# An eight-graph network layer: 0/1 products as pairs of 256-column matmuls in one region, an accumulator ring with gaps, and W layers begun inside the second convolution

## What was changed

C1, C3 and C4 no longer write high and low products side by side: each 512-column matmul becomes two of 256 columns with the same stationary tile, both accumulated in the same 256 columns. In C1 the high half carries two more columns of ones, so the counts B appear as column 256 of the accumulator. ScalarE and VectorE read the sum directly; the separate counting and the adding of halves go. The ring is laid out by places with four skipped ones, 72 in all, so that a group's predecessor in its bank is another than before. The first tile of W1 is issued ahead of the last of four C2 groups, C3 issues seven eighths of four tiles ahead of the wait for the last low half, and the mean and inverse deviation of the next graph's input are made on GpSimd in three operations on eight columns.

```diff
+X_STATS = (2, 5, 8, 8)
...
 def acc_order(NT, chunks, FT):
+    parts = [(c, f) for c in range(chunks) for f in range(FT)]
     order = [("Z", i) for i in range(NT)] + [("A", i) for i in range(NT)] + [("C1", i) for i in range(NT)]
-    order += [("C2", c * FT + f) for c in range(chunks) for f in range(FT)]
-    for i in range(NT + 2):
-        if i < NT:
-            order += [("W1x", i), ("W1", i)]
+    order += [("C2", n) for n in range(len(parts) - 1)]
+    for i in range(NT):
+        order += [("W1x", i), ("W1", i)]
+        if i == 0:
+            order.append(("C2", len(parts) - 1))
         if i >= 2:
             order.append(("W2", i - 2))
+    order += [("W2", NT - 2), ("W2", NT - 1)]
     order += [("C3", i) for i in range(NT)] + [("C4", i) for i in range(NT)]
-    return {key: n for n, key in enumerate(order)}
+    return order
+def acc_places(order):
+    skip_before = {("A", 4), ("C1", 6), ("C3", 6), ("C4", 4)}
+    places, n = {}, 0
+    for key in order:
+        if key in skip_before:
+            n += 1
+        places[key] = n
+        n += 1
+    while n % ACC_BANKS:
+        n += 1
+    return places, n
...
-        v_sb = tiles_sb[:, :, 0:2 * F].rearrange("p i (h f) -> p i h f", h=2)
+        v_hi = tiles_sb[:, :, 0:F]
+        v_hi1 = tiles_sb[:, :, 0:F + 2]
+        v_ones = tiles_sb[:, :, F:F + 2]
+        v_lo = tiles_sb[:, :, F + 2:2 * F + 2]
         uT = tiles_sb[:, :, :].rearrange("p i (h f n) -> p i h f n", h=3, f=FT)
         za = plain_sb[:, :, 0:F]
-        c0 = plain_sb[:, :, F:2 * F]
+        c0 = plain_sb[:, :, 2 * F:3 * F]
...
-            return acc_banks[NUM[key, i] % ACC_BANKS]
+            return acc_banks[PLACE[key, i] % ACC_BANKS]
...
         def bank_free(b, key, i):
-            n = NUM[key, i]
-            if n >= ACC_BANKS:
-                return (b + 1) * PER + (n - ACC_BANKS + 1)
-            last = max(m for m in range(PER) if m % ACC_BANKS == n)
-            return b * PER + (last + 1)
+            place, back = PLACE[key, i] - ACC_BANKS, 0
+            while True:
+                if place < 0:
+                    place, back = place + RING, back + 1
+                if place in AT:
+                    return (b + 1 - back) * PER + (NUM[AT[place]] + 1)
+                place -= ACC_BANKS
...
             def step(key, t, k):
-                lhs, rhs = (HT, g_sb) if key == "C4" else (H, v_sb)
-                last = nc.tensor.matmul(acc(key, t)[:, :], lhs[:, k, t * P:(t + 1) * P], rhs[:, k, :, :],
-                                        start=(k == 0), stop=(k == NT - 1))
+                lhs = (HT if key == "C4" else H)[:, k, t * P:(t + 1) * P]
+                if key == "C4":
+                    hi, lo = g_sb[:, k, 0, :], g_sb[:, k, 1, :]
+                else:
+                    hi, lo = (v_hi1 if key == "C1" else v_hi)[:, k, :], v_lo[:, k, :]
+                wide = F + 2 if key == "C1" else F
+                nc.tensor.matmul(acc(key, t)[:, 0:wide], lhs, hi, start=(k == 0), stop=False)
+                last = nc.tensor.matmul(acc(key, t)[:, 0:F], lhs, lo, start=False, stop=(k == NT - 1))
                 if k == NT - 1:
                     last.then_inc(acc_full, 1)
...
                     last = nc.tensor.matmul(tp_banks[0][:, F:2 * F], ones_sb[:, :], w2_sb[:, d, :],
                                             start=(d == 0), stop=(d == DT - 1))
                 last.then_inc(sums_full, 1)
+            def step_c2(b, n):
+                c, f = n // FT, n % FT
+                take_bank(b, "C2", n)
+                for k in range(NT):
+                    if n == 0:
+                        pe.wait_ge(acc_drained, drained(b, "C1", k))
+                    rhs = HT[:, k, c * 512:(c + 1) * 512]
+                    nc.tensor.matmul(acc("C2", n)[:, :], g_sb[:, k, 0, f * P:(f + 1) * P], rhs,
+                                     start=(k == 0), stop=False)
+                    last = nc.tensor.matmul(acc("C2", n)[:, :], g_sb[:, k, 1, f * P:(f + 1) * P], rhs,
+                                            start=False, stop=(k == NT - 1))
+                last.then_inc(acc_full, 1)
...
-                for c in range(CH):
-                    for f in range(FT):
...
+                for n in range(C2_LAST):
+                    step_c2(b, n)
                 if first:
                     sum_weights()
-                for i in range(NT):
-                    step_w1(b, i, first)
...
+                step_w1(b, 0, first)
+                step_c2(b, C2_LAST)
+                if first:
+                    pe.wait_ge(w2_ready, DT + 1)
+                for i in range(1, NT):
+                    step_w1(b, i, False)
+                    transpose_t(b, i - 1)
                     if i >= 2:
                         step_w2(b, i - 2)
                 step_w2(b, NT - 2)
                 transpose_t(b, NT - 1)
                 for t in range(2):
                     take_bank(b, "C3", t)
                     for k in range(NT - 2):
...
                             pe.wait_ge(y_split, b * (NT - 1) + (k + 1))
                         step("C3", t, k)
                 step_w2(b, NT - 1)
+                pe.wait_ge(y_split, b * (NT - 1) + (NT - 1))
                 for t in range(2):
-                    for k in range(NT - 2, NT):
-                        if t == 0:
...
+                    step("C3", t, NT - 2)
+                for t in range(2, 4):
+                    take_bank(b, "C3", t)
+                    for k in range(NT - 1):
                         step("C3", t, k)
-                for e in range(2, NT):
+                pe.wait_ge(last_split, b + 1)
+                for t in range(4):
+                    step("C3", t, NT - 1)
+                for e in range(4, NT):
                     take_bank(b, "C3", e)
                     for k in range(NT):
                         step("C3", e, k)
-                first_tiles(b, "C4", 3, NT - 2, g_ready, lambda k: g_tile(b, "C3", k))
+                first_tiles(b, "C4", 3, NT - 2, acc_drained, lambda k: drained(b, "C3", k))
...
-            def count(b, n, e, half):
-
...
+            def set_v_ones():
+                nc.scalar.activation(v_ones, ident_sb[:, 0:2 * NT].rearrange("p (i n) -> p i n", n=2), ACT.Copy,
+                                     scale=0.0, bias=1.0).then_inc(v_ones_set, 1)
             def make_g_hi(b, key, e):
-                act.wait_ge(acc_drained, drained(b, key, e))
-                nc.scalar.activation(g_sb[:, e, 0, :], sum_sb[:, e % 3, :], ACT.Copy).then_inc(g_hi_ready, 1)
+                act.wait_ge(acc_full, full(b, key, e))
+                if key == "C1":
+                    act.wait_ge(b_ready, tile(b, e))
+                nc.scalar.activation(g_sb[:, e, 0, :], acc(key, e)[:, 0:F], ACT.Copy,
+                                     scale=b_inv[:, e:e + 1]).then_inc(g_hi_ready, 1)
...
-                    if i >= NT // 2:
-
...
+                for e in range(NT):
...
+            def ln_x_all(b):
+                pool.wait_ge(x_moments, tile(b, NT - 1))
+                nc.gpsimd.tensor_tensor(x_mean[:, :], x_mv[:, :, 0], zero[:, :], ALU.add).then_inc(x_mean_ready, 1)
+                nc.gpsimd.tensor_tensor(ve[:, 0, :], x_mv[:, :, 1], eps[:, :], ALU.add).then_inc(x_ve, NT)
+                pool.wait_ge(x_ve, tile(b, NT - 1))
+                nc.gpsimd.tensor_tensor(rstd[:, 0, :], ve[:, 0, :], neg_half[:, :], ALU.pow).then_inc(x_rstd, NT)
...
-            def invert_counts(b):
-
...
+            def invert_count(b, e):
+                dve.wait_ge(acc_full, full(b, "C1", e))
+                nc.vector.tensor_scalar(cnt[:, e:e + 1], acc("C1", e)[:, F:F + 1], 1.0, None, ALU.max).then_inc(cnt_guarded, 1)
+                dve.wait_ge(cnt_guarded, tile(b, e))
+                nc.vector.reciprocal(b_inv[:, e:e + 1], cnt[:, e:e + 1]).then_inc(b_ready, 1)
             def make_g_lo(b, key, e):
                 dve.wait_ge(g_hi_ready, g_tile(b, key, e))
-                nc.vector.tensor_tensor(g_sb[:, e, 1, :], sum_sb[:, e % 3, :], g_sb[:, e, 0, :].bitcast(F32),
-                                        ALU.subtract).then_inc(g_ready, 1)
...
+                nc.vector.scalar_tensor_tensor(out=g_sb[:, e, 1, :], in0=acc(key, e)[:, 0:F], scalar=b_inv[:, e:e + 1],
+                                               in1=g_sb[:, e, 0, :].bitcast(F32), op0=ALU.mult,
+                                               op1=ALU.subtract).then_inc(acc_drained, 1)
...
-                invert_counts(b)
-                make_g(b, "C1")
-                invert_d(b)
+                for e in range(NT):
+                    invert_count(b, e)
+                    if e >= 1:
+                        make_g_lo(b, "C1", e - 1)
+                    if e == NT // 2:
+                        invert_d(b)
+                make_g_lo(b, "C1", NT - 1)
                 if first:
                     split_w1()
-                for c in range(CH):
-                    for f in range(FT):
...
+                if more:
```

(181 more changed lines are left out.)

23 lines of the change are left out of this document (1 added, 22 removed).

## The program it belongs to

```python
h = relu(layernorm(x))
agg = (adj @ h) / max(sum(adj, -1), 1e-6)
x = x + relu(concat(h, agg) @ W.T)

def hypergraph_conv(x, adj, W, b):
    H = (adj != 0)                       # 0/1
    w = adj[0, :]                        # first row
    D = H @ w; B = H.sum(axis=0)         # both inverted where > 0
    m = (H.T @ (x @ W.T)) / B[:, None]
    return (H @ m) / D[:, None] + b

h = relu(layernorm(x))
y = relu(hypergraph_conv(h, adj, W1, b1))          # 256 -> 512
y = layernorm(y) * gamma + beta
x = x + hypergraph_conv(y, adj, W2, b2) + h        # 512 -> 256
```

## The kernel as it stood

| | before |
|---|---|
| median of 3 runs | 1155.83 us |
| profiled execution, its own time | 1154.22 us |
| its span in the trace | 1152.4 us |
| TensorE matmuls busy | 1078.2 us (94%) |
| TensorE weight loads busy (overlapping) | 832.9 us (72%) |
| VectorE busy | 789.9 us (69%) |
| GpSimd busy | 412.0 us (36%) |
| ScalarE busy | 396.8 us (34%) |
| TensorE on the chain that ended last | 61% |

### Its profile

One profiled execution on the slowest core, in us unless ns is written; L12 is line 12 of the kernel. 1 busy time (PEld: TensorE's weight loads), 2 busy tenths in 40 slices (PEclk: granted clock), 3 DMA queues, 4 the chain that ended last, 5 costly groups with the idle time before them and its releaser, 6 DMA issues.

```text
span 1152.4 us, 16244 instructions
## 1 busy us (share of the span) xinstructions
PE 1078.2 (94%) x4512; PEld 832.9 (72%) x4512; DVE 789.9 (69%) x1769; ACT 396.8 (34%) x902; POOL 412.0 (36%) x820
## 2 busy tenths in 40 slices
PE   7999989989899998999989899898998989989998
PEld 4877748777487775878758687586875878758777
DVE  7878468674686756867568665686656866668664
ACT  3353313433144431444314433143331433315331
POOL 4724307242082420824208242082410824108030
PEclk9999999999999999999999999999999999999999
DMA  9630035200362002620026201262012610121001
GB/s 334 226 105 19 6 105 211 100 19 14 97 222 88 19 20 90 231 79 19 28 82 238 72 19 32 78 240 69 19 37 77 245 61 19 39 89 56 1 1 37
DMA packets 48006, 101.99 MB, mean 88 GB/s; under 512 B 5200, under 2 KB 29008, under 8 KB 47952
## 3 DMA queue, kind: packets, MB, share of 16 engines
q1 hardware_dynamic: 47952, 101.43, 25.9%
HBM read 93.00 MB, written 8.42 MB: 88 GB/s over the span
## 4 chain that ended last, share of the span: by engine, by line
PE 61%; DVE 14%; POOL 13%; issue 8%; ACT 4%; DMA 0%; DVEq 0%; SPq 0%; POOLq 0%; ACTq 0%
PE acc L371 17%; PE acc L448 11%; PE acc L437 9%; PE acc L478 5%; PE acc L480 5%; PE acc L458 5%; PE acc L419 4%; POOL s_sb L677 3%; POOL ve L645 3%; POOL s_sb L679 3%; PE tp L428 3%; POOL rstd L647 2%; DVE H L740 2%; DVE s_sb L946 2%; PE acc L413 2%
## 5 line engine op out<-in xcount | busy, mean ns | idle before, releaser
L371 PE MATMUL acc<-tiles_sb,H 128*128 128x512 f32 x1024 | 252.9, 401 | 17.6 <-DVE tiles_sb L939 12.0
L371 PEld LDWEIGHTS acc<-tiles_sb,H 128*128 128x128 f32 x1024 | 189.1, 188 | 71.9 <-DVE tiles_sb L939 15.3
L458 PE MATMUL acc<-zb,adjT_in 128*128 128x257 f32 x1024 | 224.0, 379 | 0.0
L458 PEld LDWEIGHTS acc<-zb,adjT_in 128*128 128x128 f32 x1024 | 193.9, 189 | 32.2 <-issue 3.8
L644 POOL TENSOR_TENSOR neg_mean<-zero,x_mv 128x1 f32<-128x1 f32 x64 | 24.0, 375 | 376.9 <-DVE x_mv L895 376.9
L448 PE MATMUL acc<-w_sb,zb 128*128 128x512 f32 x256 | 125.3, 653 | 27.0 <-DVE s_sb L950 27.0
L647 POOL TENSOR_TENSOR rstd<-ve,neg_half 128x1 f32<-128x1 f32 x192 | 120.2, 626 | 15.0
L437 PE MATMUL acc<-w_sb,hnT 128*128 128x256 f32 x512 | 121.8, 381 | 0.7
L448 PEld LDWEIGHTS acc<-w_sb,zb 128*128 128x128 f32 x256 | 52.9, 209 | 96.1 <-issue 88.3
L371 PE MATMUL acc<-g_sb,HT 128*128 128x512 f32 x512 | 120.8, 395 | 0.0
L371 PEld LDWEIGHTS acc<-g_sb,HT 128*128 128x128 f32 x512 | 96.0, 187 | 23.5
(11 more groups left out here) (83 smaller groups left out, 1516.3 us busy)
## 6 DMA issues: line engine op xcount, KB each, us to landing
adj_in<-in_adj SPq DMA_DIRECT2D x64, 512.0 KB, 4.5
adjT_in<-in_adj_t SPq DMA_DIRECT2D x64, 512.0 KB, 3.8
x_sb<-in_x SPq DMA_DIRECT2D x32, 256.0 KB, 8.1
out<-s_sb SPq DMA_DIRECT2D x64, 128.0 KB, 1.8
zb<-in_x_t SPq DMA_DIRECT2D x7, 1024.0 KB, 8.2
wrow<-in_adj SPq DMA_DIRECT2D x8, 512.0 KB, 8.7
mean_row<-means SPq DMA_DIRECT2D x7, 512.0 KB, 3.8
w_raw<-in_w SPq DMA_DIRECT2D x2, 512.0 KB, 7.6
```

Source lines behind the costliest of these rows:

```text
L371: last = nc.tensor.matmul(acc(key, t)[:, :], lhs[:, k, t * P:(t + 1) * P], rhs[:, k, :, :], start=(k == 0), stop=(k == NT - 1))
L458: last = nc.tensor.matmul(acc("A", i)[:, 0:F + 1], adjT_in[:, i % SLOTS, k, :], zb[:, k, :], start=(k == 0), stop=(k == NT - 1))
```

## Forecast, written ahead of the run

The prediction took TensorE to bound the kernel: 1156 us, less 73 us of waits and lower clock, plus 25 us for the halved matmuls, gave 1108 us; it predicted 1106 us, between 1076 and 1138 us.

## On the chip

Run time went down by 6.4%.

The changed kernel takes 1081.26 us (median of 4 runs, 1080.88 to 1082.73) against 1155.94 us for the kernel before in the same runs: a ratio of 0.9357, 95% interval 0.9341 to 0.9373, so 74.7 us less. Ratios are taken over all runs and can differ from the ratio of two medians in the fourth digit.

What follows compares the result with a forecast made beforehand.

Steps and rivals of the forecast that it cites:

- The wait ahead of Z: Between C4 and the next Z: nearly all of TensorE's 27.0 us wait in seven stops goes, plus 10 us of lower clock.
- The W layers: First transposition's 19.7 us wait is filled by the last C2 group, 1.5 us staying per graph; about 20 us net saved.
- C3's wait for the last low half: In C3, two more tiles cover TensorE's 12.0 us wait for the last low half.
- C1's late counts: In C1, 4 us of waiting for late counts is saved.
- The price of the pairs: In C1, C3 and C4, 0.020 us extra per fp32r matmul makes halving 1536 matmuls cost 31 us, taken as 25 us.
- The other side: Weight load unhidden at 256 columns, 0.145 us or more a matmul: 88 us lost, near 1170 us; slower given 0.10.

## Looking back

### Why the time fell, and where the prediction was right and wrong

The kernel went from 1155.9 to 1081.3 us because TensorE, which bounds it, stands still far less, and because its clock then stays at full speed. In the traces its waits fell from 70.0 to 17.7 us (52.3 us), and the mean granted clock rose from 0.982 to 1.000 (20.7 us); together 73.0 of the 73.3 us by which the span is shorter. The largest place is the change of graphs, between C4 and Z: its stops and the lower clock behind them are 40 us of the 73. Giving the accumulators other banks, with everything else as before, removes that part and took the kernel to 1112.4 us, which is 43 of the 74.7 us.

The prediction was 1106 us (its sum gave 1108), within a range of 1076 to 1138 us. The range held the time; the step that failed is the price of the halved matmuls, put at 25 us and measured at nothing. The gains were foretold as 73 us and that is what the traces show, but partly by luck: the change of graphs and C1 gave 5 us more than foretold, the W layers and C3 5 us less, and in the W layers the main cause was another.

- **The wait ahead of Z.** Foretold: 27 us of waits and 10 us of lower clock go. Measured: the 3.87 us stop per graph is gone, and Z itself went from 15.53 to 13.73 us, its granted clock from 0.89 to 1.00: 27 + 7 x 1.8 = 40 us. The prediction put this down to two causes together, later adds on VectorE and the bank that Z asks for. Either is enough: the new ring alone in the kernel before, with two adds per tile, removed the whole wait, and the old ring in the changed kernel, with one add per tile, brought back only 0.2 us a graph and a time of 1083.8 us, 2.5 us more. That in the second case it is the single add is read from the trace: the tile whose bank Z takes is drained 15.2 us after the start of C4 instead of 18.8, and only second adds are gone from VectorE's work in between. The single add was not run alone.
- **The W layers.** Foretold: about 20 us net, with 1.5 us of wait left per graph, because the last C2 group fills the wait, and with a lower clock behind the wait in every graph. Measured: C2 and the W layers together are shorter by 16.5 us in all, and 1.2 us of wait are left; in the trace of the kernel before, the clock fell in only five of the eight W stages. The main cause was another. With the W layers put back behind all of C2 the changed kernel took only 6 us more (1087.4 us), 2.4 us of that in the first graph alone. With only VectorE's statistics for the next graph moved out from between its last split and its first join, the kernel before took 1142.3 us, 13 us less: the first join came 1.1 us earlier, the wait fell from 2.8 to 1.7 us, and the W stage of a middle graph went from up to 31.4 to 28.85 us, most of the rest of which is clock. The prediction had left this move of a few small operations out of its sum.
- **C3's wait for the last low half.** Foretold: 12 us. With the old order of two tiles put back into the changed kernel it took 11.5 us more (1092.8 us). From the kernel before to the changed one the C3 stages are 10.1 us shorter in all; in two graphs half a microsecond of wait is left.
- **C1's late counts.** Foretold: 4 us. The C1 stages are 5.4 us shorter in all, and their waits, 5.3 us before, are gone; this part was not run alone.
- **The price of the pairs.** Foretold: 25 us, from the 0.020 us that a 512-column fp32r matmul takes beyond 512 columns at 2.4 GHz, taken as a cost of each matmul. It is none: with nothing but the pairs changed the kernel took 1155.0 us against 1155.7 (95% interval of the ratio 0.9992 to 1.0016), and a 256-column matmul takes 0.1167 us from start to start, half of the 0.233 us of 512. The extra goes with the columns. The prediction had compared 512 columns of fp32r with 257 columns of fp32, rows that differ in type as well as in width. Leaving this term out gives 1156 - 73 = 1083 us. The Trainium skill's page "TensorE: Matmul & The Clock Gate" (section "Wait — 56ns, not 53.3ns?") gives N/2.4 plus about 2.5 ns from start to start when warm; by an estimate from that, 512 columns would take 0.216 and 256 columns 0.109 us. These fp32r rows differ, with 0.233 and 0.117 us: 8% and 7% above that estimate, and 9% above N/2.4 in both, so the surplus is not a fixed amount, and the measurement decides.
- **The other side.** The strongest way to a slower kernel, a weight load that 256 columns (0.107 us) can't hide so that each matmul takes 0.145 us or more, did not come about: the changed kernel's trace has 6048 matmuls and 6048 weight loads, and the 256-column matmuls, each with a load of its own, start 0.117 us apart. No run here shows the 0.145 us.
- **Slips.** The prediction called a graph 138 us long. From one Z to the same Z of the next graph it is 143.3 us before and 132.5 us after. Its 0.219 us for an fp32 pass of 257 columns, 28.00/128, counts the tail of the last one; from the start of A to the start of C1 it is 27.65/128 = 0.216 us. No term rests on either.

What stays open: how much lower clock follows a given wait. The runs show that it is not a property of the wait alone, and none of them settles what decides it.

### What to carry to other kernels

When an engine that bounds a kernel waits for a bank, look first at whose drain it asks for: a different place in the ring can be worth as much as making the drain faster, and the two don't add up. Here the ring was worth 43 us in the kernel before and 2.5 us in the changed one. Small operations that stand between two links of a latency chain (here 0.9 us of statistics between a split and a join) count in full, though they are nothing in a table of busy times. Before a per-instruction extra is charged to a change that halves the instructions, find a row of the same type and another width, or run the halved form alone: one length can't tell a cost per instruction from a cost per column.

### What the runs showed of the hardware

- fp32r matmuls with a 128 x 128 stationary tile take 0.117 us for 256 columns and 0.233 us for 512, back to back at a granted clock of 1.00: 0.456 ns a column in both, with a weight load for each.
- After a stop of TensorE the clock can fall to its lower level (1.2 GHz; 0.52 of full speed on average over 3.3 us behind a wait of 2.8 us in the kernel before). But the same wait of 2.8 us was followed by a clock of 1.00 in the second graph of that kernel and in four graphs with the new ring alone. Behind the same 3.9 us wait Z took 15.39 to 15.54 us in the kernel before and 15.23 to 16.66 us when only the statistics were moved. So taking one wait away can give back or cost 1.1 to 1.7 us behind another.
